# Longer buffer rings, later context products, shorter transposing transfers, and the first layernorm moved from VectorE to ScalarE in a fused transformer block

**Profiler page.** How to read it: one execution, slowest core, us unless ns; L and a number is a source line. 1 busy time by engine, 2 the same in 40 slices (tenths; PEclk the granted TensorE clock), 3 DMA queues, 4 the chain that set the end, 5 groups by cost and what they waited for, 6 DMA issues and landing times.

```text
span 2030.2 us, 29599 instructions; the slowest of 8 cores (2007.1 to 2030.2 us)
## 1 busy us (share of the span) xinstructions
PE 1908.2 (94%) x9069; PEld 870.6 (43%) x9252; DVE 1037.9 (51%) x1641; ACT 935.2 (46%) x1260; POOL 419.0 (21%) x526
## 2 busy tenths in 40 slices
PE   6997988999999799989999999999999999899996
PEld 2443443444444344434444444444444444344442
DVE  0323773778798787334454444444444445443332
ACT  1333543656677563134445554545455545532221
POOL 1233332222322112011121122111211221210000
PEclk9998998999999999999999999999999999999998
DMA  9798769847853836563223223323222232853342
GB/s 149 128 156 139 158 145 172 142 104 150 155 95 63 107 91 184 107 141 56 56 49 61 53 53 63 57 54 53 51 60 54 52 63 51 168 143 148 146 164 86
DMA packets 126937, 209.33 MB, mean 103 GB/s; under 512 B 80576, under 2 KB 80576, under 8 KB 118464
## 3 DMA queue, kind: packets, MB, share of 16 engines
q0 software_dynamic: 24192, 88.09, 26.9%
q1 hardware_dynamic: 102592, 119.33, 22.8%
HBM read 227.57 MB, written 42.21 MB: 133 GB/s over the span
## 4 chain that ended last, share of the span: by engine, by line
PE 80%; DMA 10%; issue 3%; DVE 3%; POOL 2%; ACT 1%; SPq 1%; another core or an unknown queue 0%; DVEq 0%; ACTq 0%; POOLq 0%
PE pj L699 60%; PE s_ps L712 9%; PE c_ps L725 9%; DMA rr_res<-recip 3%; DMA rb<-rr_res 3%; DMA xw<-xT 2%; DMA xb_res<-z 1%; PE misc L761 1%; DVE acc L944 1%; DMA ws<-wq 1%; PE misc L745 1%; DVE z L1009 0%; POOL ctx L1102 0%; POOL small L1109 0%; DVE acc L923 0%
## 5 line engine op out<-in xcount | busy, mean ns | idle before, releaser
L839 ACT ACTIVATE pt<-s_ps,mbias 128x1024 bf16<-128x1024 f32 (+1 forms) x608 | 621.0, 1026 | 430.3 <-PE s_ps L712 408.5
L699 PE MATMUL pj<-x2T,ws 128*128 128x512 bf16 x3008 | 711.3, 381 | 10.6 <-DVE ws L1028 5.7
L699 PEld LDWEIGHTS pj<-x2T,ws 128*128 128x128 bf16 x3072 | 293.4, 98 | 345.8 <-issue 17.8
L725 PE MATMUL c_ps<-pt,v 128*128 128x512 bf16 (+3 forms) x1171 | 329.2, 360 | 25.9 <-POOL pt L1080 19.1
L699 PE MATMUL pj<-xw,ws 128*128 128x512 bf16 x1126 | 283.3, 392 | 35.7 <-DMA xw<-xT 19.8
L944 DVE TENSOR_TENSOR acc<-acc,pt 128x1024 f32<-128x1024 f32 x216 | 270.9, 1254 | 29.5 <-ACT pt L839 21.1
L699 PE MATMUL pj<-wo,ctx 128*128 128x512 bf16 x1001 | 248.2, 384 | 4.0 <-POOL ctx L1102 1.9
L699 PE MATMUL pj<-wp,ctx 128*128 128x512 bf16 x1003 | 223.8, 382 | 5.6 <-POOL ctx L1102 4.7
L1102 POOL TENSOR_TENSOR ctx<-cf,rb 128x512 bf16<-128x512 f32 x128 | 171.8, 1343 | 156.5 <-DMA rb<-rr_res 155.9
L899 DVE RECIPROCAL recip<-misc 16x32 f32<-16x32 f32 x128 | 44.0, 344 | 306.7 <-PE misc L761 291.7
L699 PEld LDWEIGHTS pj<-xw,ws 128*128 128x128 bf16 x1152 | 111.5, 100 | 168.6 <-issue 53.6
(11 more groups left out here) (68 smaller groups left out, 1033.4 us busy)
## 6 DMA issues: line engine op xcount, KB each, us to landing
rb<-rr_res SPq DMA_DIRECT2D x128, 256.0 KB, 4.1
ws<-wq POOLq DMA_DIRECT2D x56, 512.0 KB, 9.2
z<-x SPq DMA_DIRECT2D x16, 1024.0 KB, 6.6
x_res<-z SPq DMA_DIRECT2D x16, 1024.0 KB, 4.9
ws<-wqk POOLq DMA_DIRECT2D x32, 512.0 KB, 5.7
z<-x_res SPq DMA_DIRECT2D x16, 1024.0 KB, 4.9
out<-z SPq DMA_DIRECT2D x16, 1024.0 KB, 3.9
xw<-xT POOLq DMA_DIRECT2D x16, 512.0 KB, 14.9
```

The source lines that it names most:

```text
L699: ins = t.matmul(pj[gi % 2][:, :], lhs, rhs, start=(c == 0), stop=(c == NCH - 1))
L725: ins = t.matmul(c_ps[:, q0:q0 + n], vb[:, c * 128:(c + 1) * 128], pt[g % N_PT][:, o:o + n], start=(st.first and m == 0), stop=(st.last an ...
L839: s.activation(pt[g % N_PT][:, 0:o + n], s_ps[g % 2][:, 0:o + n], AF.Exp, bias=mbias[sid % 4][:, :]).then_inc(exp_done, 1)
```

**Old kernel.**

| | before |
|---|---|
| time, median of 3 | 2043.41 us (2031.74 to 2079.46) |
| the profiled execution: time / span of its slowest core (6) | 2031.69 us / 2030.2 us |
| spans of the other cores | 2007.1 to 2024.6 us |
| TensorE busy | 1908.2 us, 94% |
| VectorE, ScalarE, GpSimd busy | 1037.9, 935.2, 419.0 us |
| granted TensorE clock, mean | 0.979 |
| VectorE L1009, normalising `z` (both layers) | 1.3 us for one tile of 128x2048 |

**Task.**

```python
def layer(x):
    x = layernorm(x + attn(x))        # 16 query heads of 128, one shared key/value head, causal
    x = layernorm(x + ffn(x))         # 16 heads, each with its own q, k, v
    return x

def attn(x):
    q, k, v = split(x @ Wqkv.T + b)   # 2048 + 128 + 128 columns
    ctx = softmax(causal(q @ k.T / sqrt(128))) @ v
    return ctx @ out_w.T + out_b

def ffn(x):
    # the last 8 of the 128 columns of a head's q and k are exchanged between
    # q and k where w_rec > 0.1
    q, k, v = heads(x @ (Wa * col_scale))
    return (softmax(causal(q @ k.T / sqrt(128))) @ v) @ Wp
```

**Modification.**

- `cf` for blocks from 16 on: 6 buffers instead of 4 (10 instead of 8 in the first 16 blocks); `rb` and `recip`: 4 instead of 2 each.
- The context product of a block is put 26 us (first ten blocks of each window of the first attention, but for the last eight blocks in all) or 14 us (the next four) after its row sums, where it was 16; the last two blocks of a window come 11 us after, where it was 16; the last eight blocks of the first attention and all of the second stay at 11. Loading `rb` is put 8 or 4 us after, where it was 6.
- Query projections of windows 1 and 2 and some output tiles change places. The `wo`, `wp` and `xT` loads are spaced otherwise, and one weight load and the second head's exchange of columns (`blend`) come 3 ticks earlier.
- Each transposing transfer of 128 x 2048 becomes four of 128 x 512, placed 3.5 or 2.25 us apart.
- The first layer's output tile is normalised by ScalarE in two instructions of 128 x 1024, as z * rstd + (-mean * rstd), the last product being one more instruction on GpSimd; VectorE's instruction of 128 x 2048 goes for this layer and stays for the second.
- Memory for the longer rings comes from a scratch area of 8192 bytes a partition, where the start of the constants had lain at 16928.

The diff, cut to its core:

```diff
@@ -21,13 +21,15 @@
 ISQ = 1.0 / math.sqrt(128.0)
 EPS = 1e-5
 
-CONST0 = 16928
-A0 = 19424
+SCRATCH = 8192
+CONST0 = SCRATCH + 544
+A0 = CONST0 + 2496
 SLOT = 16384
 R0 = A0 + 9 * SLOT
 N_PT = 5
-N_CF = 4
-N_RB = 2
+N_CF = 6
+N_RB = 4
+N_REC = 4
...
@@ -210,13 +212,13 @@
     if w == 0:
         if p < 6:
             return queries_of(p, 1) + queries_of(p + 2, 0)
-        return [("K", 0, 1), ("V", 0, 1)] if p == 6 else queries_of(6, 1)
+        return [("Q", 12, 1), ("K", 0, 1), ("V", 0, 1)] if p == 6 else [("Q", 13, 1)]
     tiles = tiles_of(w - 1)
     if w == 1:
-        share = [0, 3, 3, 3, 3, 4, 0, 0]
-        out = {0: queries_of(7, 1), 6: [("K", 0, 2), ("V", 0, 2)]}.get(p, [])
-        later = queries_of(0, 2) + queries_of(2, 2) if p == 6 else queries_of(1, 2) + queries_of(3, 2)
-        return out + tiles[sum(share[:p]):sum(share[:p + 1])] + (later if p >= 6 else [])
+        share = [0, 3, 4, 4, 4, 1, 0, 0]
+        later = {0: queries_of(7, 1), 5: [("K", 0, 2), ("V", 0, 2)], 6: queries_of(0, 2) + queries_of(1, 2),
+                 7: queries_of(2, 2) + queries_of(3, 2)}.get(p, [])
+        return tiles[sum(share[:p]):sum(share[:p + 1])] + later
     if w == 2:
         share = [0, 3, 3, 3, 3, 4, 0, 0]
         first = {0: queries_of(4, 2), 1: queries_of(5, 2), 2: queries_of(6, 2), 3: queries_of(7, 2),
...
@@ -242,7 +244,7 @@
 TICKS[5].tags += [("scores", 0), ("scores", 1)]
 for _u in range(32):
     _at = len(TICKS)
-    step_ticks(range(BLOCKS[2 * _u].steps[0], sb_last(_u) + 1), first_fill(_u))
+    step_ticks(range(BLOCKS[2 * _u].steps[0], sb_last(_u) + 1), first_fill(_u), None, 2 if _u == 9 else 0)
     if _u + 1 < 32:
         TICKS[_at + (1 if _u >= 8 else 0)].tags.insert(0, ("stat", _u + 1))
...
@@ -329,14 +331,16 @@
 
 
 
-CF_BUF = [n % 8 if n < 16 else n % 4 for n in range(NB)]
+CF_BUF = [n % (N_CF + 4) if n < 16 else (n - 16) % N_CF for n in range(NB)]
 CF_PREV = [max([m for m in range(n) if CF_BUF[m] == CF_BUF[n]], default=None) for n in range(NB)]
 NORM_TICK = {}
 for _n in range(NB):
     _i = SUM_TICK[_n]
     do(_i, ("rr", _n))
-    do(max(_i + 1, at_time(start(_i) + (6.0 if _n < 56 else 3.5))), ("rb", _n))
-    NORM_TICK[_n] = at_time(start(_i) + (16.0 if _n < 56 else 11.0))
+    _late = _n < 56 and _n % 16 < 10
+    do(max(_i + 1, at_time(start(_i) + (8.0 if _late else 4.0 if _n < 56 else 3.5))), ("rb", _n))
+    _at = at_time(start(_i) + (26.0 if _late else 14.0 if _n < 56 and _n % 16 < 14 else 11.0))
+    NORM_TICK[_n] = max(_at, NORM_TICK[_n - 1] if _n else 0)
     do(NORM_TICK[_n], ("norm", _n))
 
 for _n in range(NB):
...
             FIRST_OF_5 = _l
-            do(MID0 + 11, ("weights", _l))
+            do(MID0 + 8, ("weights", _l))
         else:
             do(max(_free[_e], 0), ("weights", _l))
...
@@ -411,10 +418,14 @@
         do(_i, ("ln", _a, _j))
         _i += 1
         do(_i, ("rstd", _a, _j))
-        do(_i, ("apply", _a, _j))
+        if _a == 0:
+            do(_i + 1, ("apply", _a, _j, 0))
+            _i += 2
+            do(_i, ("apply", _a, _j, 1))
+            do(_i, ("cast", _j))
+        else:
+            do(_i, ("apply", _a, _j))
         do(_i, ("store", _a, _j))
-        if _a == 0:
-            do(_i, ("cast", _j))
         _first = min(GROUP_TICK[(_o, _j, ew)] for ew in range(4))
         _prev = [m for m in Z_USE if Z_BUF[m] == Z_BUF[(_a, _j)] and Z_USE[m] == Z_USE[(_a, _j)] - 1]
...
@@ -440,8 +451,10 @@
 for _j in range(NJ):
     _i = max(GROUP_TICK[("O1", _j, ew)] for ew in range(4)) + 3
     _t = max(start(_i) + 9.0, start(GROUP_TICK[TURN_ROOM[_j // 4]] + 1), _free)
-    _free = _t + (14.0 if _j < 8 else 9.0)
-    do(at_time(_t), ("turn", _j))
+    _gap = 3.5 if _j < 8 else 2.25
+    _free = _t + 4 * _gap
+    for _q in range(4):
+        do(at_time(_t + _gap * _q), ("turn", _j, _q))
 
 for _g in GROUPS:
     if _g[0] in ("V", "v"):
...
@@ -453,19 +466,20 @@
 
 
 for _i in range(4):
-    do(sb_tick(9 + _i, 3), ("x", 2, _i))
-    do(sb_tick(14 + _i, 3), ("x", 3, _i))
+    do(sb_tick(9 + _i, 3 if _i < 3 else 0), ("x", 2, _i))
+    do(sb_tick(16 + _i, 3), ("x", 3, _i))
+WO_AT = [(1, 0), (1, 2), (2, 1), (3, 0), (3, 2), (4, 0), (4, 2), (5, 1), (6, 0), (6, 2), (7, 0), (7, 2), (8, 1), (8, 4),
+         (9, 0), (9, 2)]
 for _n in range(16):
-    _u, _k = 1 + _n // 2, 2 * (_n % 2)
-    do(sb_tick(_u, _k), ("wo", _n // 4, _n % 4))
+    do(sb_tick(*WO_AT[_n]), ("wo", _n // 4, _n % 4))
 for _e in range(4):
     for _i in range(4):
-        do(GROUP_TICK[("v", H - 1, _e)] + 1, ("wp", _e, _i))
+        do(GROUP_TICK[("v", H - 1, _e)] + 1 + _i, ("wp", _e, _i))
 for _h in range(H):
     if _h == 0:
         do(sb_tick(31, 10), ("blend", 0))
     elif _h == 1:
-        do(HEAD_TICK[0] - 1, ("blend", 1))
+        do(HEAD_TICK[0] - 4, ("blend", 1))
     else:
         do(HEAD_TICK[_h - 2] + 12, ("blend", _h))
...
 
+                def apply_first(j, half):
+
+                    b, no = Z_BUF[(0, j)], TILE_NO[(0, j)]
+                    m = small[no % 2]
+                    seen.wait_ge(rstd_done, no + 1)
+                    cols = z[b][:, half * 1024:(half + 1) * 1024]
+                    s.activation(cols, cols, AF.Identity, bias=m[:, 6:7], scale=m[:, 5:6]).then_inc(ln_done, 1)
+
                 seen.wait_ge(const_ok, 3)
...
                     for gi in waiting:
                         square(gi)
+                    for what in tick.todo:
+                        if what[0] == "apply" and what[1] == 0:
+                            apply_first(what[2], what[3])
 
             @block.vector
...
@@ -894,9 +923,9 @@
                             seen.wait_ge(exp_done, SHIFT_END[i - 4] + 1)
                         v.reduce_max(mbias[i % 4][:, :], misc[:, 0:128], axis=AX.X, negate=True).then_inc(misc_out, 1)
                     else:
-                        if i >= 2:
-                            seen.wait_ge(rec_out[i % 2], 16 * (i // 2))
-                        v.reciprocal(recip[i % 2][:, :], misc[0:16, 0:32]).then_inc(misc_out, 1)
+                        if i >= N_REC:
+                            seen.wait_ge(rec_out[i % N_REC], 16 * (i // N_REC))
+                        v.reciprocal(recip[i % N_REC][:, :], misc[0:16, 0:32]).then_inc(misc_out, 1)
 
...
@@ -1106,11 +1135,16 @@
                     m = small[no % 2]
                     seen.wait_ge(const_ok, 1)
                     seen.wait_ge(ln_step, 5 * no + 5)
-                    p.tensor_tensor(m[:, 5:6], m[:, 4:5], mhalf[:, :], op=ALU.pow).then_inc(rstd_done, 1)
+                    if a == 1:
+                        p.tensor_tensor(m[:, 5:6], m[:, 4:5], mhalf[:, :], op=ALU.pow).then_inc(rstd_done, 1)
+                        return
+                    p.tensor_tensor(m[:, 5:6], m[:, 4:5], mhalf[:, :], op=ALU.pow).then_inc(rstd_step, 1)
+                    seen.wait_ge(rstd_step, j + 1)
+                    p.tensor_mul(m[:, 6:7], m[:, 1:2], m[:, 5:6]).then_inc(rstd_done, 1)
 
                 def cast(j):
                     b = Z_BUF[(0, j)]
-                    seen.wait_ge(ln_done, TILE_NO[(0, j)] + 1)
+                    seen.wait_ge(ln_done, LN_NO[(0, j)])
                     p.dma_start(xb_d[j * 128:(j + 1) * 128, :], z[b][:, :]).then_inc(cast_out[b], 16)
 
                 def load_weights(load):
...
@@ -1188,10 +1222,10 @@
                 def store_sums(n):
                     seen.wait_ge(misc_out, MISC_NO[("rowsum", n)])
                     y.dma_start(rr_d[n, :].rearrange("(b j) -> b j", b=16),
-                                recip[n % 2][:, :]).then_inc(rec_out[n % 2], 16)
+                                recip[n % N_REC][:, :]).then_inc(rec_out[n % N_REC], 16)
 
                 def load_sums(n):
-                    seen.wait_ge(rec_out[n % 2], 16 * (n // 2 + 1))
+                    seen.wait_ge(rec_out[n % N_REC], 16 * (n // N_REC + 1))
                     if n >= N_RB:
...
                                 z[b][:, :]).then_inc(z_out[b], 16)
 
-                def turn(j):
+                def turn(j, q):
+
                     w = j // 4
                     seen.wait_ge(proj_done, GROUP_NO[TURN_ROOM[w]] + 1)
                     seen.wait_ge(cast_out[Z_BUF[(0, j)]], 16 * Z_USE[(0, j)])
                     if j >= 4:
-                        seen.wait_ge(turned[j % 4], 16 * w)
-                    dst = x2T[w][:, :].rearrange("p (c s) -> p c s", c=NCH)[:, :, j % 4 * 128:(j % 4 + 1) * 128]
-                    y.dma_start(dst, xb_d[j * 128:(j + 1) * 128, :].rearrange("p (c f) -> p c f", c=NCH),
+                        seen.wait_ge(turned[j % 4], 64 * w)
+                    dst = x2T[w][:, q * 2048:(q + 1) * 2048].rearrange("p (c s) -> p c s", c=4)
+                    dst = dst[:, :, j % 4 * 128:(j % 4 + 1) * 128]
+                    src = xb_d[j * 128:(j + 1) * 128, q * 512:(q + 1) * 512]
+                    y.dma_start(dst, src.rearrange("p (c f) -> p c f", c=4),
                                 transpose=True).then_inc(turned[j % 4], 16)
 
```

(36 more changed lines are left out.)

**Predicted.** The prediction took TensorE, busy 94% of the span, to bound the kernel. From the profiled 2031.7 us it took 36 us regained and added 3 us for ScalarE: 1999 us, range 1965 to 2032.

**After the run.** Run time went up by 1.3%.

The changed kernel is slower, by about 1%: 2061.15 us (median of 4; 2049.4 to 2197.37) against 2037.58 us, ratio 1.0129 with a 95% interval of [1.0076, 1.0182]. Measured once more beside the kernel before it took 2043.57 us against 2026.83 us, ratio 1.0067 [1.0040, 1.0093]. The medians are of all executions, but every ratio leaves out those in which one die ran over 1% longer at a lower clock, or which took over 1.5% more than the kernel's fastest. In two of the three executions behind the first ratio one pair of cores had a mean granted clock of 0.962 to 0.966 and ended 22 to 35 us behind the middle one of the other cores. No pair stood out like that in the second measurement, so 1.0067 is the better measure of the change itself.

A forecast was written before the change was run, and what follows sets the result against it.

The forecast's parts named there:

- a little over half of 64.5 us of idle time and lost clock: Four 50 us stretches: 40 us TensorE idle plus 24.5 us lost clock; some 36 us expected back.
- The wait that was to pass off: GpSimd's context product waiting for a store of reciprocals that took 21.80 us to land; most was to leave the path.
- The third stretch: Third 50 us stretch: TensorE idle 13.2 us, clock 0.83 worth 8.5 us, after a 6.39 us transposing transfer and slow store.
- ScalarE's halves: First layer's normalising on ScalarE: about 2.1 us a tile, 33 us in sixteen tiles, of which 3 us was charged.
- The strongest way to the other side: ScalarE waits at its normalisation, exponentials queue behind; sixteen waits of 3 us cost 48, giving 2045 us.
- The last stretch: Fourth 50 us stretch: 9.5 us idle, clock 0.86 worth 7 us; little gain, last products and masks hardly change distance.

**Why the prediction was wrong.**

The main cause of the slower kernel: normalising on ScalarE, one to two ticks later, and the denser order of output tiles meet at the two `z` buffers that the first layer's tiles share there. The way from the last eviction of a tile over normalising, the bf16 copy to HBM (some 7 us) and the reload of the next tile (7 to 9 us) grew from 25.8 and 28.6 us to 33.6 and 41.7 us at the two tiles whose buffers are wanted again in window 1 of the first attention (medians of eight cores). VectorE stood at the bias addition until the reload landed (19.4 us on core 0), and TensorE behind it for VectorE's shift (15.8 us on the profiled core). That window took 190.8 us; with VectorE normalising and the same order it took 169.2 us, with ScalarE and the old order 179.5 us. With normalising put back on VectorE alone the kernel took 2018.31 us against 2029.54 us (ratio 0.9949, interval 0.9921 to 0.9978), where the changed kernel had 1.0129 and, measured again, 1.0067. With the old tile order put back alone the ratio was 1.0004 (0.9965 to 1.0042).

A second loss is not explained. In the second measurement's trace, window 1 took 191.3 us against 183.1 us before, and the stretch from the first attention's last exponential to the end of the second attention's first head 172.1 us against 163.2 us, with a wait for the transposed output in it. That stretch is longer in every variant: 168.7 us without ScalarE's normalising and the new order, and 168.1 us with ScalarE's normalising alone in the kernel before. No run separates its causes.

- *Forecast: 1999 us, a little over half of 64.5 us of idle time and lost clock comes back by longer rings, later products and transposes in quarters.* This step failed. With just these parts left in (VectorE and the old order put back) the ratio was 1.0010 (0.9992 to 1.0028), and even that holds 7.2 us of a shorter drain of GpSimd's queue at the end (1.69 us, 8.88 before), which the forecast did not have. The wait that was to pass off stayed for the most part: GpSimd's context products waited 124.5 us in sum for their reloaded row sums before and 110.0 us with these parts, 125.7 us in the changed kernel. The quarters held SyncE's queue longer than the whole transfers had, 90.7 to 94.2 us in sum on a core of the changed kernel, 75.8 to 82.2 us before. And TensorE's waits moved but did not shrink, 86.4 us in sum before and 90.9 us with these parts (means of eight cores). Window 1 did get shorter in the trace, 175.8 us from 183.1, but window 2 took 203.0 us from 197.1 and the stretch up to the end of the second attention's first head 168.7 us from 163.2. In that last stretch a wait of 5.7 us for the exchange of columns went, and one of 10.3 us for the transposed output came (means of eight cores).
- *The third stretch, 13.2 us idle with the clock at 0.83, was read as a lasting cost of transposes ahead of small stores.* The chain was read rightly, but it was one core's accident: over the same 50 us the other seven cores of that execution were idle 3.0 to 5.9 us. A term that was a third of the sum rested on the slowest core alone. And the wait of value matmuls for GpSimd's masks did not pass off: over the whole kernel it is 15.8 us before and 24.2 us after, in the mean of the cores (14.7 us with VectorE and the old order put back).
- *ScalarE's halves were charged 3 us, since ScalarE has room.* It has: it waited 5.1 us in all at them. They were charged as busy time, 2.1 us a tile, though 2.5 us by the trace (1.235 us a half). What they cost is latency in a loop of two buffers, and the sum never held that loop against a tile's period. Before the change there was next to nothing to spare: at the first tile the reload landed 25.8 us after the eviction and the buffer's next use began at 25.9 us, after VectorE had waited 4.2 us for it; at the second it landed at 28.6 us and was used at 29.8 us (medians of eight cores).
- *The strongest way to the other side was exponentials queueing behind a ScalarE that waits, 2045 us.* The direction and nearly the size of the second measurement (2043.57 us) came out, but by luck, for the way was another: TensorE's wait for exponentials is 3.0 us in the mean of the cores, and VectorE, which had lost work, was the one that stood.
- *The order of tiles was not in the sum.* It is the part that decides the sign: with VectorE it gains 6.6 us in window 1 over the same kernel in the old order, with ScalarE it loses 11.3 us.
- *The last stretch, expected to gain little: right.* Over the last third of the second attention's exponentials (312.6 us before, 314.3 us after) TensorE's idle time was 11.9 us before and 13.4 us after, in the mean of the cores.

**What to carry to other kernels.**

Moving an instruction to an idle engine is priced by the loop of buffers it lies in, not by that engine's room: add up the way from release to reuse (last eviction, normalising, copy out, reload) and hold it against the period in which the buffer is wanted, before making that period shorter in the same change. Two edits that are harmless one by one can each take the same slack; undo them singly and both, and look at all four corners. Look at every core before a wait of the slowest one becomes a term of the sum. And before a gain is credited to the part that was meant to bring it, look for others in the same change: here a drain at the end was 7.2 us shorter.

**What the runs showed of the hardware.**

- In the first trace cores 4 and 5 had a granted clock of 0.81 for one stretch of 161.2 us from 367 us on, while TensorE was fully busy; cores 6 and 7 of the same die, and the other die, had 1.00 nearly all that time. Window 2 took 220.1 us on cores 4 and 5, and 194.3 to 201.4 us on the others. All other falls of the clock in the traces before and after were to 0.50 (1.2 of 2.4 GHz), and came when TensorE had just stood idle, as in the stalls at 250 to 300 us. The Trainium skill ("TensorE: Matmul & The Clock Gate", section "Seeing it yourself") tells of a current limit that takes a whole die to 13/16, or 81.2%, of the clock. The level agrees with the 0.81; here it held a pair of cores of a die and not the other two, so on the unit the measurement differs from the page.
- A ScalarE activation of 128x1024 took 1.235 us with float32 in and out of SBUF, and 1.026 us as an exponential out of PSUM into bf16.
- Before the change GpSimd's queue took 8.88 us to drain at the end of the program, after it 1.69 us, the same on all eight cores. The change had set the scratch area for transfers to 8192 bytes; that this is the reason is likely, not shown.
